# Score maxima carried by transfers into the operands of the scores, and an attention pipeline one batch deeper, in a one-core transformer block chain

### Which function is being tuned?

```python
scores = jnp.einsum('bhqd,bhkd->bhqk', qh, kh) / jnp.sqrt(jnp.float32(Hd))
attn = jax.nn.softmax(scores, axis=-1)
out = jnp.einsum('bhqk,bhkd->bhqd', attn, vh)
out = out.transpose(0, 2, 1, 3).reshape(B, S, D)
return out @ Wo.T + bo
```

### What does the change do?

- `pe_scoresT` no longer has the selector products. Its contraction has 52 rows instead of 48: four rows behind the query stack hold the maxima (two terms for each group of heads), and four rows behind the key stack hold ones or zeros that choose the group.
- The maxima's rows are brought there by four transfers per batch from `maxrows`, on SyncE's queue (`sp_max_rows`); `maxrows` has two buffers. The constant rows are loaded with the keys, by two more transfers per chunk.
- The loop is one batch deeper: turn `i` scores batch i+2 and transposes the maxima of batch i+1. It has one turn more per attention.
- SyncE's other work is moved: the weights that it loaded during the first attention are issued by GpSimd, as are the query loads of chunks 1 to 3 of the later attentions; the loads for the experts' shared part are issued ahead of the query stores; the later keys come behind the last maxima.
- The feed-forward work that VectorE does beside the first attention is done in later turns.

```diff
+KM = 52
...
-        STK_DMAS = 13
+        STK_DMAS = 15
...
+                if w == 1:
+                    sp.dma_start(slot[64 * half + KR:64 * half + KM].rearrange("p h b t -> p (h b t)"),
+                                 I["max_rows"].bitcast(BF16)).then_inc(sem or s_stk[c], 16)
...
         def pe_maxT(pe, l, b):
             n = B * l + b
             pe.wait_ge(s_mparts, past(n))
-            pe.wait_ge(s_exp, past(2 * (n - 1)))
+            pe.wait_ge(s_mt, past(n - 1))
+            pe.wait_ge(s_exp, past(2 * (n - 2)))
...
         def pe_scoresT(pe, l, b, pair):
 
             n = B * l + b
-            pe.wait_ge(s_mt, past(n))
+            if pair == 0:
+                pe.wait_ge(s_mt, past(min(n + 1, B * l + B - 1)))
+                pe.wait_ge(s_mq[n % 2], 64 * (n // 2 + 1))
             pe.wait_ge(s_exp, past(2 * (n - 1) + pair))
-            for half in range(2):
-                r = slice(64 * half, 64 * half + KR)
-                pe.matmul(prob_ps[pair][:, half, :], selb[r, pair, :], maxrows[r, :], start=True, stop=False)
             for j in range(GH):
                 h = GH * pair + j
                 for half in range(2):
-                    q, k = stacks(b, half)
-                    mm = pe.matmul(prob_ps[pair][:, half, j * P:(j + 1) * P], k[:, h, :], q[:, h, :],
-                                   start=False, stop=j == GH - 1)
+                    q, k = stacks(b, half, KM)
+                    mm = pe.matmul(prob_ps[pair][:, half, j * P:(j + 1) * P], k[:, h, :], q[:, h, :], start=True, stop=True)
...
         def act_maxima(act, l, b):
             n = B * l + b
             act.wait_ge(s_mtp, past(n))
-            act.wait_ge(s_st, past(2 * (2 * (n - 1) + 1) + 1))
-            act.activation(maxrows[:], prob_ps[0][:, 0, 0:GH * P // 2].bitcast(BF16), ACT.Copy).then_inc(s_mt, 1)
+            if n >= 2:
+                act.wait_ge(s_mq[n % 2], 64 * (n // 2))
+            act.activation(maxrows[:, n % 2, :], prob_ps[0][:, 0, 0:GH * P // 2].bitcast(BF16), ACT.Copy).then_inc(s_mt, 1)
+
+        def sp_max_rows(sp, l, b):
+
+            n = B * l + b
+            sp.wait_ge(s_mt, past(n))
+            for half in range(2):
+                r = 64 * half
+                for pair in range(2):
+                    sp.dma_start(q_slot[b // CB][r + KR:r + KM, GH * pair:GH * pair + GH, b % CB],
+                                 maxrows[r:r + 4, n % 2, :].rearrange("r (j t) -> r j t", j=GH)).then_inc(s_mq[n % 2], 16)
...
+        def queries_pool(pool, l):
+            for c in range(1, NC):
+                stored(pool, qjob(l, c))
+                sp_load(pool, l, c, 0, s_stkq[c - 1])
 
         def batches(i):
 
-            return [i + k if 0 <= i + k < B else None for k in (-2, -1, 0, 1)]
+            return [i + k if 0 <= i + k < B else None for k in (-2, -1, 0, 1, 2)]
...
-            for i in range(-1, B + 2):
-                two, one, this, ahead = batches(i)
+            for i in range(-2, B + 2):
+                two, one, this, ahead, far = batches(i)
                 if one is not None:
                     pe_scoresT(pe, l, one, 1)
-                if ahead is not None:
-                    pe_scores(pe, l, ahead, 0)
+                if far is not None:
+                    pe_scores(pe, l, far, 0)
...
-                if this is not None:
-                    pe_maxT(pe, l, this)
+                if ahead is not None:
+                    pe_maxT(pe, l, ahead)
...
-        def attention_sp(sp, l, c):
-            sp.wait_ge(s_av, past(2 * (B * l + c * CB + CB - 1) + 1))
-            sp_load_values(sp, l, c + 2)
+        def attention_sp(sp, l):
+            for b in range(B):
+                sp_max_rows(sp, l, b)
+                c = b // CB - 1
+                if b % CB == 2 and 0 <= c < 2:
+                    sp.wait_ge(s_av, past(2 * (B * l + c * CB + CB - 1) + 1))
+                    sp_load_values(sp, l, c + 2)
...
             sp.wait_ge(s_const, 8)
-            for group, s_group in ((loads_mid, s_wmid), (loads, s_w)):
-                for t, s in group:
-                    sp.dma_start(t, s).then_inc(s_group, 16)
-            attention_sp(sp, 0, 0)
-            for group, s_group in ((loads7, s_w7), (loads1, s_w1)):
-                for t, s in group:
-                    sp.dma_start(t, s).then_inc(s_group, 16)
-            attention_sp(sp, 0, 1)
+            attention_sp(sp, 0)
...
+            for group, s_group in ((loads_mid, s_wmid), (loads7, s_w7), (loads, s_w), (loads1, s_w1)):
+                for t, s in group:
+                    pool.dma_start(t, s).then_inc(s_group, 16)
```

More of the change, by code:

```diff
@@ L94, in make_constants @@
     c["perm"] = perm
[L95 to L100, removed]
     angle = 2 * np.pi * (np.outer(p, p) % P) / P
@@ L121 @@
 CONSTS = make_constants()
+ONES = np.array([0x3F803F80], np.uint32).view(np.float32)[0]
+MAX_ROWS = np.zeros((2, 2, 2, CB * GH * P // 2), np.float32)
+MAX_ROWS[0, :, 0] = ONES
+MAX_ROWS[1, :, 1] = ONES
+MAX_ROWS = MAX_ROWS.reshape(4, CB * GH * P)
 CORDER = list(CONSTS)
@@ L202, in build_program @@
         mpad = sb("mpad", [P, 2, GH, P], BF16)
-        maxrows = sb("maxrows", [P, GH * P], BF16)
-        selb = sb("selb", [P, 2, P], BF16)
+        maxrows = sb("maxrows", [P, 2, GH * P], BF16)
         probs = sb("probs", [P, 2, 2 * GH * P])
@@ L337, in build_program @@
         s_stk = [sem(f"s_stk{c}") for c in range(NC)]
+        s_stkq = [sem(f"s_stk_queries{c}") for c in range(1, NC)]
         s_stk0 = [sem(f"s_stk_first{c}") for c in range(NC)]
         s_sc, s_max, s_mparts, s_mtp, s_mt = item("s_sc"), item("s_max"), item("s_mparts"), item("s_mtp"), item("s_mt")
+        s_mq = [sem("s_max_rows_even"), sem("s_max_rows_odd")]
         s_xb, s_pad = sem("s_xb"), sem("s_pad")
@@ L629, in stacks_ready, with stacks @@
                 pe.wait_ge(s_stk0[c], 16 * (STK_DMAS - 1))
-            pe.wait_ge(s_stk[c], 16 * (STK_DMAS * l + 1))
-        def stacks(b, half):
-            r = slice(64 * half, 64 * half + KR)
+            own = STK_DMAS if c == 0 else STK_DMAS - 6
+            pe.wait_ge(s_stk[c], 16 * (own * l + 1))
+            if c > 0 and l > 0:
+                pe.wait_ge(s_stkq[c - 1], 16 * 6 * l)
+        def stacks(b, half, rows=KR):
+            r = slice(64 * half, 64 * half + rows)
             return q_slot[b // CB][r, :, b % CB], k_slot[b // CB][r, :, b % CB]
@@ L912, in queries_sp @@
                 sp_store(sp, qjob(l, c), qk_dram[l][0, c])
-                stored(sp, qjob(l, c))
-                sp_load(sp, l, c, 0)
+                if c == 0:
+                    stored(sp, qjob(l, c))
+                    sp_load(sp, l, c, 0)
+        def queries_pool(pool, l):
+            for c in range(1, NC):
+                stored(pool, qjob(l, c))
+                sp_load(pool, l, c, 0, s_stkq[c - 1])
         def batches(i):
-            return [i + k if 0 <= i + k < B else None for k in (-2, -1, 0, 1)]
+            return [i + k if 0 <= i + k < B else None for k in (-2, -1, 0, 1, 2)]
         def attention_pe(pe, l, near_end=None, tail=None):
@@ L943, in attention_pe @@
                     pe_values(pe, l, one, 0)
-                if this is not None:
-                    pe_maxT(pe, l, this)
+                if ahead is not None:
+                    pe_maxT(pe, l, ahead)
                 if one is not None:
                     pe_values(pe, l, one, 1)
-                if ahead is not None:
-                    pe_scores(pe, l, ahead, 1)
+                if far is not None:
+                    pe_scores(pe, l, far, 1)
                 if two is not None:
@@ L962, in attention_dve @@
             dve.memset(chain_ps[:, :, 0:2 * P], 0.0).then_inc(s_pad, 1)
[L963 to L966, removed]
+            for i in range(-2, B + 2):
+                two, one, this, ahead, far = batches(i)
+                if far is not None:
+                    dve_max(dve, l, far, 0)
                 if two is not None:
@@ L969, in attention_dve @@
                     dve_norm(dve, l, two)
-                if ahead is not None:
-                    dve_max(dve, l, ahead, 1)
+                if far is not None:
+                    dve_max(dve, l, far, 1)
                 if two is not None:
                     dve_update(dve, l, two)
-                if ahead is not None:
-                    dve_maxhi(dve, l, ahead)
+                if far is not None:
+                    dve_maxhi(dve, l, far)
                 if two is not None:
                     dve_batch_stats(dve, ch, l, two)
-                if ahead is not None:
-                    dve_maxlo(dve, l, ahead)
+                if far is not None:
+                    dve_maxlo(dve, l, far)
                 if beside is not None:
@@ L983, in attention_act @@
         def attention_act(act, l):
-            for i in range(-1, B + 1):
-                two, one, this, ahead = batches(i)
+            for i in range(-2, B + 1):
+                two, one, this, ahead, far = batches(i)
```

(21 more changed lines are left out.)

### What did one profiled run look like?

The page is one execution under the profiler, slowest core; times in us unless marked ns, Lnnn a source line. Parts: engine busy times, 40 slices in busy tenths (PEclk is TensorE's granted clock), DMA queues, the critical chain, the costliest instruction groups (busy, mean ns, idle before and its releaser), DMA issues.

```text
span 713.3 us, 15181 instructions
## 1 busy us (share of the span) xinstructions
PE 576.8 (81%) x5342; PEld 357.6 (50%) x5343; DVE 444.6 (62%) x1204; ACT 332.3 (47%) x583; POOL 128.6 (18%) x179
## 2 busy tenths in 40 slices
PE   4866999887888983699897399999995569996586
PEld 4853555576662222256566266565664236663133
DVE  5756699648482667378774444434446458996775
ACT  3654576544443540377662122222221247774787
POOL 3346011122020002200000260000036210222210
PEclk9996899969867995689986599999998679998555
DMA  5399820024495000773608610111137176000001
GB/s 164 94 271 269 165 58 3 2 85 142 92 226 144 1 0 0 126 135 80 115 27 262 206 63 16 37 37 37 37 75 106 42 136 116 28 3 1 0 16 45
DMA packets 51583, 61.70 MB, mean 86 GB/s; under 512 B 9552, under 2 KB 42576, under 8 KB 49216
## 3 DMA queue, kind: packets, MB, share of 16 engines
q1 hardware_dynamic: 47616, 50.56, 30.2%
q0 software_dynamic: 2944, 9.90, 6.0%
q10 hardware_dynamic: 960, 0.40, 0.2%
HBM read 39.92 MB, written 20.91 MB: 85 GB/s over the span
## 4 chain that ended last, share of the span: by engine, by line
PE 57%; DVE 25%; issue 8%; ACT 6%; DMA 2%; SPq 1%; POOLq 0%; POOL 0%; DVEq 0%; ACTq 0%
DVE negm L715 6%; PE score_ps L1704 5%; PE chain_ps L689 5%; PE chain_ps L1719 5%; PE prob_ps L1705 5%; PE score_ps L651 4%; PE prob_ps L671 3%; PE chain_ps L710 3%; PE prob_ps L1711 2%; PE prob_ps L676 2%; PE prob_ps L1489 2%; PE prob_ps L463 2%; DVE stats_all L777 2%; PE chain_ps L705 2%; PE prob_ps L661 2%
## 5 line engine op out<-in xcount | busy, mean ns | idle before, releaser
L715 DVE TENSOR_REDUCE negm<-score_ps 128x8 f32<-128x1024 f32 x96 | 117.4, 1223 | 35.3 <-PE score_ps L651 33.7
L803 ACT ACTIVATE probs<-prob_ps 128x1024 f32<-128x1024 f32 x96 | 95.2, 1024 | 5.6 <-PE prob_ps L676 4.6
L1792 DVE TENSOR_TENSOR tws<-tws,prob_ps 128x512 f32<-128x512 f32 x39 | 26.8, 687 | 81.2 <-ACT tws L1774 81.2
L1774 ACT ACTIVATE tws<-score_ps 128x512 f32<-128x512 f32 x39 | 23.3, 597 | 103.5 <-PE prob_ps L1705 103.5
L689 PE MATMUL chain_ps<-probs,v_in 128*18 128x128 f32 x1536 | 64.0, 286 | 4.5 <-issue 3.9
L1015 POOL TENSOR_TENSOR rstd<-vareps,neg_half 128x4 f32<-128x4 f32 x24 | 25.5, 1063 | 218.2 <-DVE vareps L772 218.2
L1704 PE MATMUL score_ps<-wmoe,xs 128*128 (+1 forms) x78 | 43.0, 635 | 6.5 <-issue 5.9
L797 ACT ACTIVATE maxrows<-prob_ps 128x512 bf16<-128x512 bf16 x48 | 28.7, 597 | 41.1 <-PE prob_ps L661 41.1
L1719 PEld LDWEIGHTS chain_ps<-wmoe,ymask 128*128 128x128 f32 x312 | 38.0, 191 | 14.8 <-issue 12.7
L689 PEld LDWEIGHTS chain_ps<-probs,v_in 128*18 128x18 f32 x1536 | 35.2, 100 | 19.7 <-issue 11.8
L1719 PE MATMUL chain_ps<-wmoe,ymask 128*128 (+1 forms) x312 | 42.5, 279 | 1.7 <-DVE ymask L1797 1.7
(11 more groups left out here) (339 smaller groups left out, 1252.7 us busy)
## 6 DMA issues: line engine op xcount, KB each, us to landing
qk_parts<-parts SPq DMA_DIRECT2D x48, 192.0 KB, 5.2
wmoe<-qk_parts SPq DMA_DIRECT2D x48, 128.0 KB, 5.4
wmoe<-in_L_ffn_W SPq DMA_DIRECT2D x24, 256.0 KB, 5.6
v_rows<-wmoe SPq DMA_DIRECT2D x12, 432.0 KB, 6.5
v_in<-v_rows SPq DMA_DIRECT2D x12, 432.0 KB, 4.9
wmoe<-qk_parts POOLq DMA_DIRECT2D x24, 128.0 KB, 9.8
k_own<-qk_parts SPq DMA_DIRECT2D x24, 128.0 KB, 6.2
xr<-rows_dram SPq DMA_DIRECT2D x39, 64.0 KB, 1.8
```

The costliest lines, as they stand in the source:

```text
L715: dve.tensor_reduce(negm[:, n % 2, pair, :], score_ps[:].rearrange("p f (h k) -> p (f h) k", h=GH), AX.X, ALU.max, negate=True).then_inc(s ...
L803: act.activation(probs[:, pair, :], prob_ps[pair][:].rearrange("p f n -> p (f n)"), ACT.Exp, scale=float(1 / np.sqrt(HD))).then_inc(s_exp, 1)
L1792: dve.tensor_tensor(gl[:, u, :], gl[:, u, :], bank[2 + u][:], ALU.mult).then_inc(s_g, 1)
```

### What were the times without the change?

| | |
|---|---|
| median of three runs | 714.99 us |
| profiled execution, its own time | 715.15 us |
| its span | 713.3 us |
| TensorE busy | 576.8 us (81%) |
| VectorE busy | 444.6 us (62%) |
| ScalarE busy | 332.3 us (47%) |
| GpSimd busy | 128.6 us (18%) |
| 70 to 80 us, first attention: TensorE, VectorE busy; DMA engines' share | 8.32, 6.50 of 10 us; 1.06 |
| 100 to 120 us, first attention: TensorE, VectorE, ScalarE busy | 18.49, 18.75, 13.62 of 20 us |
| 315 to 335 us, second attention: the same | 19.88, 18.00, 15.26 of 20 us |
| 620 to 640 us, third attention: the same | 19.65, 17.94, 14.61 of 20 us |

### What happened to the run time?

The kernel now needs 11.1% more time.

The changed kernel takes 791.95 us (median of four, 789.29 to 797.2) beside 713.22 us of the kernel before in the same runs: the ratio is 1.111, with a 95% interval of 1.104 to 1.119. It is 11% slower, and the predicted range (699 to 720 us) does not hold it. The profiled execution has a span of 787.3 us, 74.0 us more than before.

The account below looks back on a forecast made before the run. TensorE was taken to set the steady attention's pace, with VectorE next at 3.7 us per batch. The sum was 715 - 10 - 2 - 3 - 2 + 6 + 4 = 708 us, range 699 to 720.

Parts of the forecast that it names:

- 4 us for everything that waits on transfers: Small transfers stall two or three batches at the first attention's start; value loads delay two batches per attention: 4 us lost.
- The transfers fit in 4.5 us: Maxima transfers per batch: four issues at 0.43 us and 1.8 us to landing make 3.5 us, within about 4.5 us.
- The extra turn: Each attention's loop: a turn with maxima alone plus one without, less one full turn; about 2 us each, 6 in all.
- The gain per batch: Steady batches of the second and third attention: at most about 0.4 us back per batch, 24 x 0.4 = 10 us.
- The 39.7 us busy of the removed products: On TensorE: the change removes 192 products, 39.7 us or 0.83 us per batch, of which not all is gained.
- the next bound at 3.7 us per batch: Behind TensorE in steady batches stands VectorE, at 4.14 - 0.44 = 3.7 us per batch, which limits the gain.
- 15 us for the removed products: Gains counted in the attentions: 10 us in steady batches, 2 us in the first attention, 3 us in shorter drains.
- The strongest way to slower: Transfers land 6 us or more after the copy; 16 to 20 batches take 1.5 us longer: about 735 us.
- the 2 us that GpSimd's query loads should give back: Query stacks that no longer wait for stores in SyncE's order give perhaps 2 us back.

### Why was the prediction wrong?

The prediction was 708 us, a small gain over 715, and the kernel takes 792 us beside 713 us of the kernel before.

**The main cause is a load of values that is issued too late**, and the step that failed is the one that put 4 us for everything that waits on transfers: two batches per attention delayed by value loads on the same queue, and two or three slow batches at the first attention's start. The prediction saw that values and maxima share SyncE's queue, but priced no wait of the scores for the values themselves. That wait is what happens. The values of the next chunk are issued behind the maxima transfers of a batch, about 2.7 us of queue, and a batch later than their buffer is free; and since the loop is one batch deeper, the scores, which wait for keys, queries and values of a chunk together, ask for them one batch sooner. In the third attention of the kernel before, the load was issued 10.4 us ahead of the next chunk's first scores; now it is issued at 668.38 us, 1.0 us after TensorE has stopped for it at 667.3 us, and 6.7 us after the last product on the values' buffer ended (661.7 us). Six such waits make 25.8 us of idle TensorE. TensorE takes its work in a fixed order, so everything behind those scores stands too, and then runs at half clock for a while. With this load alone moved one batch forward and ahead of the maxima, the kernel took 753.0 us instead of 792.0: 39 us of the 79; the stretches from first to last exponential became 45 us shorter, about 7.5 us for each of the six seams. Batch and order were moved together, so how much each of the two does was not separated. The depth is not enough by itself: with the deeper loop in the kernel before, and SyncE's order as it was, the load came 6.0 us ahead of the scores, and nothing waited for it.

**"The transfers fit in 4.5 us" was right in the steady part and wrong at the starts.** In the steady part the period is 3.90 us with and without the transfers, although an issue costs 0.67 us and not the 0.43 us of the sum. At the start of an attention nothing hides them: from the copy to the product that reads the rows are 15.0, 6.4 and 8.9 us. The prediction allowed for slow batches at the start of the first attention alone. With the values loaded early and the experts' weights issued first, leaving the transfers out (and with them the subtraction of the maxima) saved 21 us between two profiled executions, 745.8 and 724.8 us; the stretches from first reduction to first exponential became 16 us shorter.

**The extra turn was put at 2 us per attention, 6 us in all, and the deeper loop cost 8 us.** With it put into the kernel before, the time was 724.0 us against 715.6 us (ratio 1.013, interval 1.009 to 1.018), so this term was about right. In the profiles the first exponential comes 3.9 us later in each attention, 11.8 us in all, and the stretches from first to last exponential give 8.0 us back. That is 3.8 us of the 7.5 us between the two spans; the rest lies outside these stretches, and its cause stays open.

**The gain per batch was put at 0.4 us and is 0.24 us**, 4.14 to 3.90 us. The 39.7 us busy of the removed products were not 0.83 us per batch of TensorE's time. In the kernel before, two of these products, one for each half of the rows, run at once, and what follows begins before they end; its timeline in the third attention:

```profile
617.00 0.39 PE L671 MATMUL prob_ps<-maxrows,selb 48*128 48x512 bf16 x2
617.01 0.43 PEld L676 LDWEIGHTS prob_ps<-wmoe 48*128 48x128 bf16 x8
...
617.22 0.39 PE L676 MATMUL prob_ps<-wmoe 48*128 48x128 bf16 x8
```

The next products begin 0.22 us after the pair, so the two pairs of a batch cost about 0.45 us of TensorE's time. Some 0.2 us of that turn into a new wait: in the changed kernel the output projection comes so soon that its weights wait for ScalarE's copy (0.21 us at 662.62 us in its third attention). VectorE, which the prediction took as the next bound at 3.7 us per batch, did not set it: at 3.90 us per batch it still waits 0.44 us for scores. TensorE's own order sets the period. The Trainium skill, "TensorE: Matmul & The Clock Gate", Part 3 on packing small matmuls, describes such products in different row groups of the array that run at the same time; this trace agrees, since both products of a pair lie within the same 0.39 us and the next ones start after 0.22 us.

**The expert stage was not in the prediction at all, and it costs 11 us.** In the kernel before, SyncE loaded the third attention's first keys during the second attention; the change puts them behind its last maxima. They then fill the DMA engines when the experts' weights and rows are wanted. Rates in the 40 slices of 416 to 456 us of the changed kernel:

```profile
DMA  9999999999999999999999999999999999963105
GB/s 131 131 131 131 131 131 131 131 123 158 131 151 195 358 377 352 351 350 355 344 348 347 345 353 337 361 346 356 336 356 343 335 354 354 362 216 136 60 16 163
```

For 13 us the engines are busy at 131 GB/s with the keys, and the 350 GB/s of the weights come after. The first expert tile waits 20.2 us instead of 8.9 us. With the values early, issuing the weights ahead of the keys changed nothing (20.0 us), as the rows stand behind both. Keys loaded by GpSimd during the second attention brought the wait to 8.5 us, but the maxima's rows then landed late twice, that attention became 12.6 us longer, and the kernel's time did not move (755.8 us against 753.0). So it is shown that the keys behind the second attention cause this wait. Whether it is their bytes in the DMA engines or their place in SyncE's queue was not varied by itself. The bytes are the likelier: with the weights first the rows were issued 3.9 us sooner after the attention, and the first tile came no sooner (41.5 us after the last exponential, beside 41.4).

**What is left of the gain.** With values and keys early and no maxima transfers at all the kernel took 719.5 us in one execution, beside 711.7 to 720.7 us of the kernel before: the shorter period gives back no more than the deeper loop takes, even if the transfers were free. Beside the 724.0 us of the deeper loop with the products kept, that is some 5 us, where the prediction had 15 us for the removed products. The strongest way to slower that the prediction named, maxima transfers that land late wherever the DMA engines are busy and end at 735 us, does happen at the starts; it is not what cost most.

What stays open: the 2 us that GpSimd's query loads should give back were not isolated. The time between the first and the second attention differs by up to 6 us among the changed kernel and the five variants of it (162.6 to 169.0 us) though none of the variants alters that part, so single profiles cannot show it.

### What carries over to other kernels?

When work is put on a queue in a loop, ask first what the queue did there before and how far ahead of its use: a load issued a batch late and behind 2.7 us of small transfers cost 39 us here, where the shorter period gives 0.24 us per batch, at most 12 us over 48 batches. A deeper pipeline also moves every "ready" wait one turn forward, which brought the load 4.4 us closer to its use here, so each load's distance from its use has to be read again. And what a removed product can give back is at most the distance from its start to the next start in the timeline, 0.45 us per batch here and not the 0.83 us of busy time.

### What did the runs show of the hardware?

In the changed kernel a wait of 4.1 us on TensorE was followed by 9.5 us at a granted clock of 0.50 to 0.56, in which 16 value products took 1.06 us instead of 0.63 us; the exponentials around it came 7.7 us later in all. The Trainium skill, "TensorE: Matmul & The Clock Gate", Part 1, states two levels of this clock, 1.2 GHz after idleness and 2.4 GHz when busy; the granted 0.50 and 1.00 here agree.

Moving loads to another engine's queue did not keep them out of the way. With keys issued by GpSimd beside them, maxima transfers issued by SyncE were used only 7.0 us after their issue, and TensorE waited 5.65 us for them; in the kernel without keys there it waited at most 0.76 us in that stretch. The Trainium skill, "DMA: Bandwidth & Descriptors", section "Issuing engines are not separate DMA queues", says that transfers of all engines run on the same 16 DMA engines and interleave; this run agrees.
